# Inverse square roots through logarithm and exponential, one table set behind the recurrent stage, a split first layernorm and a 512-column first sweep

### What does this kernel compute?

```python
def _layernorm(x, axis=-1, eps=1e-05):
    m = jnp.mean(x, axis=axis, keepdims=True)
    v = jnp.var(x, axis=axis, keepdims=True)
    return (x - m) / jnp.sqrt(v + eps)
...
    h = relu(einsum('ts,bsh->bth', adj, x @ Wg0 + bg0))
    h = relu(einsum('ts,bsh->bth', adj, h @ Wg1 + bg1))
    for p in range(1, MAX_SKIP + 1):          # four sweeps, windows of p nodes
        nw = Tv // p
        wins = h[:, :nw * p, :].reshape(Bv * nw, p, Hd)
        last = _lstm_last(Wih[p - 1], Whh[p - 1], bih[p - 1], bhh[p - 1], wins)
        idx = jnp.arange(nw) * p + (p - 1)
        h = h.at[:, idx, :].set(last.reshape(Bv, nw, Hd))
...
        # one step of _lstm_last
        g = x_t @ Wih.T + h @ Whh.T + bias
        i, f, gg, o = jnp.split(g, 4, axis=-1)
        c = sigmoid(f) * c + sigmoid(i) * tanh(gg)
        h = sigmoid(o) * tanh(c)
```

### Which lines change?

Inverse roots are taken on ScalarE as exp(-0.5 * ln(var + eps)), except that of the second layernorm's first group, which stays a power on GpSimd. Table sets are loaded by name: one with tanh ahead of the recurrent stage, one with ln and exp ahead of and behind it. The first layernorm normalises group 0 on VectorE and group 1 on ScalarE, as scale and bias, and two later evacuations of PSUM are moved from ScalarE to VectorE. Sweep one has one step of 512 columns per group, with a bank for each gate, and the order of the units follows. The cell with a forget gate is formed by three VectorE operations in place of two. ScalarE takes all gates of a unit and then the tanh of its cell, for every unit. Three warming matmuls are dropped.

```diff
...
-KEEP_WARM = 9
+KEEP_WARM = 6
...
-    STEPS = [(1, 0, h * GRP // 2, GRP // 2, P) for h in range(2)]
-    STEPS += [(p, s, 0, GRP, P // p) for p in range(2, SKIPS + 1) for s in range(p)]
+    STEPS = [(p, s, P // p) for p in range(1, SKIPS + 1) for s in range(p)]
     LAST = len(STEPS) - 1
 
-    UNITS = [(0, 0), (1, 0), (0, 1), (2, 0), (1, 1)]
-    UNITS += [unit for k in range(3, LAST + 1) for unit in ((k, 0), (k - 1, 1))] + [(LAST, 1)]
+    UNITS = [(0, 0), (0, 1), (1, 0)]
+    UNITS += [unit for k in range(2, LAST + 1) for unit in ((k, 0), (k - 1, 1))] + [(LAST, 1)]
...
-            return bank(g, 2 * (k % 2) + q // 2)[:, (q % 2) * SLOT:(q % 2) * SLOT + width(k)]
-
-        def gate_banks(k):
-
-            return ((SLOT_I, SLOT_G), (SLOT_O,) if STEPS[k][1] == 0 else (SLOT_F, SLOT_O))
+            if STEPS[k][0] == 1:
+                return bank(g, gates_of(k).index(q))
+            return bank(g, 2 * ((k + 1) % 2) + q // 2)[:, (q % 2) * SLOT:(q % 2) * SLOT + width(k)]
+
+        def opens_bank(k, q):
+            return STEPS[k][0] == 1 or q == SLOT_I or q == (SLOT_F if STEPS[k][1] else SLOT_O)
...
-            inverse_roots(0)
             for g in range(G):
                 spread_even_nodes(g)
-            inverse_roots(1)
+            pool.wait_ge(S["var_ok"], 1)
+            nc.gpsimd.tensor_tensor(rstd[:, 1, 0, :], var_eps[:], mhalf[:], ALU.pow).then_inc(S["powered_ok"], 1)
...
-                pe.wait_ge(S["ax1_ok"], g + 1)
+            for g, ready in enumerate(("ax1v_ok", "ax1_ok")):
+                pe.wait_ge(S[ready], 1)
                 project(bank(g, 3), ax1[:, g, :], wg0, start=False).then_inc(S["h1_mm"], 1)
...
+            load_set = nc.scalar.preload_act_table_set
+            load_set("natural_log")
             act.wait_ge(S["ones_ok"], 1)
-            activation(table_in[:, 0:1], ones[:, 0:1], ACT.Ln)
             act.wait_ge(S["s_early"], 16)
             activation(log_adj[:], adj, ACT.Ln, bias=eps_col[:]).then_inc(S["logadj_ok"], 1)
-            activation(table_in[:, 1:2], ones[:, 0:1], ACT.Exp)
+            load_set("natural_log_exp_and_others")
...
-            evacuate(ax1, 2, "ax1_mm", "ax1_ok")
+
+            def inverse_root(j, g, n):
+
+                act.wait_ge(S["mv_ok"], G * j + g + 1)
+                activation(log_var[:, j, g, :], moments[:, j, g, :, 1], ACT.Ln,
+                           bias=ln_eps[:, 0:1] if j == 2 else ln_eps[:, 1:2]).then_inc(S["root_ok"], 1)
+                act.wait_ge(S["root_ok"], n)
+                activation(rstd[:, j, g, :], log_var[:, j, g, :], ACT.Exp, scale=-0.5).then_inc(S["rstd_ok"], 1)
+
+            inverse_root(0, 0, 1)
+            inverse_root(0, 1, 2)
+            act.wait_ge(S["x1shift_ok"], 1)
+            for b in range(GRP):
+                activation(tile(x1[:, 1, :], b), tile(bank(1, 1), b), ACT.Identity, bias=x1_shift[:, b:b + 1],
+                           scale=rstd[:, 0, 1, b:b + 1]).then_inc(S["x1s_ok"], 1)
+            act.wait_ge(S["ax1_mm"], 2)
+            copy(ax1[:, 1, :], bank(1, 2)).then_inc(S["ax1_ok"], 1)
             evacuate(h1, 3, "h1_mm", "h1_ok", ACT.Relu)
             evacuate(ah1, 0, "ah1_mm", "ah1_ok")
...
+            act.wait_ge(S["h2_mm"], 1)
+            activation(h_all[:, batches(0), :], by_batch(bank(0, 1)), ACT.Relu).then_inc(S["h2_ok"], 1)
+            load_set("exp_and_others")
+
+
+            def gates(k, g):
+                p, s = STEPS[k][:2]
+                for q in gates_of(k):
+                    act.wait_ge(S["l_gate"], banks_until(k, g, q))
+                    m = activation(gate_out(k, g, q), gate_at(k, g, q), ACT.Tanh, scale=0.5 if p == 1 else 0.25,
+                                   bias=gate_bias[:, p - 1, q:q + 1])
+                    if q == SLOT_G:
+                        m.then_inc(S["l_ig"], 1)
+                    if q == SLOT_F:
+                        m.then_inc(S["l_f"], 1)
...
-            first_gate(*UNITS[0])
-            other_gates(*UNITS[0])
-            for n, unit in enumerate(UNITS):
-                after = UNITS[n + 1:n + 2]
-                for u in after:
-                    if ahead(n) or first_early(unit, u):
-                        first_gate(*u)
-                    if ahead(n):
-                        other_gates(*u)
+            for unit in UNITS:
+                gates(*unit)
                 squash(*unit)
-                for u in after:
-                    if not ahead(n) and not first_early(unit, u):
-                        first_gate(*u)
-                    if not ahead(n):
-                        other_gates(*u)
+            load_set("natural_log_exp_and_others")
...
             keep_x2T(0)
+            inverse_root(1, 1, 3)
             three_x2(0)
             relu_h1(0)
             keep_x2T(1)
             three_x2(1)
             relu_h1(1)
             keep_n2(1)
-            load_table(ACT.Sqrt)
-            root_of(2, 0)
+            inverse_root(2, 0, 4)
             keep_x3T(0)
-            root_of(2, 1)
-            load_table(ACT.Exp)
+            inverse_root(2, 1, 5)
             keep_queries(0)
             exponentials(0)
             exponentials(1)
             keep_pT(0)
-            load_table(ACT.Sqrt)
             keep_pT(1)
-            root_of(3, 0)
+            inverse_root(3, 0, 6)
             result(0)
-            root_of(3, 1)
+            inverse_root(3, 1, 7)
             result(1)
...
+            def minus_mean(j, g, out):
+
+                return v.scalar_tensor_tensor(out=out, in0=moments[:, j, g, :, 0], scalar=-1.0, in1=rstd[:, j, g, :],
+                                              op0=ALU.mult, op1=ALU.mult)
+
+            for g in range(G):
+                dve.wait_ge(S["r1_mm"], g + 1)
+                moments_of(0, g, tiles(bank(g, 1)))
+            dve.wait_ge(S["rstd_ok"], 1)
+            for b in range(GRP):
+                if b == 2:
+                    dve.wait_ge(S["rstd_ok"], 2)
+                    minus_mean(0, 1, x1_shift[:]).then_inc(S["x1shift_ok"], 1)
+                normalise_tile(0, 0, b, tiles(bank(0, 1)), x1[:, 0, :]).then_inc(S["x1_ok"], 1)
+            dve.wait_ge(S["ax1_mm"], 1)
+            v.tensor_copy(ax1[:, 0, :], bank(0, 2)).then_inc(S["ax1v_ok"], 1)
+            dve.wait_ge(S["h2_mm"], 2)
+            v.tensor_scalar(h_all[:, batches(1), :], by_batch(bank(1, 1)), 0.0, None, ALU.max).then_inc(S["h2v_ok"], 1)
...
             def new_cell(k, g):
-                w = width(k)
-                now, cell = gate_t[:, g, k % 2], gate_t[:, g, (k + 1) % 2, SLOT_S, 0:w]
-                dve.wait_ge(S["l_act"], nth(k, g))
+                w, cell = width(k), cell_of(k, g)
+                i, gg, f = [gate_out(k, g, q) for q in (SLOT_I, SLOT_G, SLOT_F)] if STEPS[k][1] else \
+                    [gate_out(k, g, q) for q in (SLOT_I, SLOT_G)] + [None]
+                dve.wait_ge(S["l_ig"], nth(k, g))
                 if STEPS[k][1] == 0:
-                    v.scalar_tensor_tensor(out=cell, in0=now[:, SLOT_I, 0:w], scalar=1.0, in1=now[:, SLOT_G, 0:w],
+                    v.scalar_tensor_tensor(out=cell, in0=i, scalar=1.0, in1=gg,
                                            op0=ALU.add, op1=ALU.mult).then_inc(S["l_cell"], 1)
                     return
-                done(v.scalar_tensor_tensor(out=uw[:, g, :, 0:w], in0=now[:, SLOT_F:SLOT_I + 1:2, 0:w], scalar=1.0,
-                                            in1=now[:, SLOT_G:SLOT_S + 1, 0:w][:, ::-1, :],
+                v.scalar_tensor_tensor(out=input_gated[:, g, 0:w], in0=i, scalar=1.0, in1=gg,
+                                       op0=ALU.add, op1=ALU.mult)
+                dve.wait_ge(S["l_f"], nth_with_f(k, g))
+                done(v.scalar_tensor_tensor(out=cell_kept[:, g, 0:w], in0=f, scalar=1.0, in1=cell_of(k - 1, g),
                                             op0=ALU.add, op1=ALU.mult))
-                v.scalar_tensor_tensor(out=cell, in0=uw[:, g, 0, 0:w], scalar=0.5, in1=uw[:, g, 1, 0:w],
+                v.scalar_tensor_tensor(out=cell, in0=cell_kept[:, g, 0:w], scalar=0.5, in1=input_gated[:, g, 0:w],
                                        op0=ALU.mult, op1=ALU.add).then_inc(S["l_cell"], 1)
...
-            new_cell(*UNITS[0])
-            for n, unit in enumerate(UNITS):
-                if ahead(n):
-                    new_cell(*UNITS[n + 1])
+            for unit in UNITS:
+                new_cell(*unit)
                 new_h(*unit)
                 if unit == UNITS[-2]:
                     dve.wait_ge(S["r2_mm"], 1)
                     moments_of(1, 0, tiles(bank(0, 2)))
-                if not ahead(n) and n + 1 < len(UNITS):
-                    new_cell(*UNITS[n + 1])
...
```

More of the change, by code:

```diff
@@ L99, in build @@
         warm = sb("warm", [P, BANK], BF16)
-        table_in = sb("table_in", [P, 2])
         eps_col = sb("eps_col", [P, 1])
@@ L160, in build @@
         gate_t = sb("gate_t", [P, G, 2, 5, SLOT])
-        uw = sb("uw", [P, G, 2, SLOT])
+        input_gated = sb("input_gated", [P, G, SLOT])
```

(115 more changed lines are left out.)

### What did one profiled run look like?

One profiled execution on the slowest core, in us unless ns is written; L12 is line 12 of the kernel. 1 busy time (PEld: TensorE's weight loads), 2 busy tenths in 40 slices (PEclk: granted clock), 3 DMA queues, 4 the chain that ended last, 5 costly groups with the idle time before them and its releaser, 6 DMA issues.

```text
span 122.0 us, 1827 instructions; the slowest of 8 cores (121.3 to 122.0 us)
## 1 busy us (share of the span) xinstructions
PE 109.2 (90%) x649; PEld 84.3 (69%) x649; DVE 71.9 (59%) x242; ACT 66.8 (55%) x176; POOL 14.2 (12%) x39
## 2 busy tenths in 40 slices
PE   5999997999999979999989979989799997899910
PEld 1399573597795858779889879967658763486700
DVE  1837896999900154384465653656883069668670
ACT  4068724021156795956777786774135462746770
POOL 6941000002400040230000000000330000000000
PEclk9999999999999999999999999999999999999996
DMA  4599950000000000000000000000000000000013
GB/s 91 148 329 315 334 193 0 3 0 0 0 0 5 0 3 0 0 0 0 0 0 5 0 0 0 0 5 0 0 0 3 0 0 0 0 5 0 0 51 121
DMA packets 2312, 4.91 MB, mean 40 GB/s; under 512 B 512, under 2 KB 896, under 8 KB 2304
## 3 DMA queue, kind: packets, MB, share of 16 engines
q1 hardware_dynamic: 2016, 4.74, 12.2%
q10 hardware_dynamic: 288, 0.07, 0.3%
HBM read 4.28 MB, written 0.52 MB: 39 GB/s over the span
## 4 chain that ended last, share of the span: by engine, by line
PE 64%; DVE 19%; ACT 12%; issue 2%; ACTq 0%
PE ps L538 22%; PE ps L373 11%; PE ps L385 6%; ACT gate_t L749 5%; PE ps L500 3%; DVE stats L988 3%; ACT tanh_c L769 2%; PE ps L649 2%; PE ps L629 2%; PE ps L394 2%; DVE uw L1030 2%; PE ps L560 2%; PE ps L600 2%; PE ps L432 1%; PE ps L527 1%
## 5 line engine op out<-in xcount | busy, mean ns | idle before, releaser
L749 ACT ACTIVATE gate_t<-ps,gate_bias 128x128 f32<-128x128 f32 (+2 forms) x78 | 26.7, 410 | 7.5 <-PE ps L538 7.3
L538 PE MATMUL ps<-hid,lw 128*128 128x128 f32 (+2 forms) x96 | 15.2, 306 | 0.5 <-DVE hid L1043 0.5
L538 PEld LDWEIGHTS ps<-hid,lw 128*128 128x128 f32 x96 | 13.5, 191 | 1.4 <-DVE hid L1043 0.9
L538 PE MATMUL ps<-h_all,lw 128*128 128x256 f32 x52 | 12.3, 389 | 0.8 <-DVE h_all L1043 0.7
L538 PEld LDWEIGHTS ps<-h_all,lw 128*128 128x128 f32 x52 | 9.6, 189 | 3.8 <-DVE h_all L1043 1.6
L769 ACT ACTIVATE tanh_c<-gate_t 128x256 f32<-128x256 f32 (+2 forms) x22 | 7.7, 356 | 6.1 <-DVE gate_t L1033 5.0
L1027 DVE SCALAR_TENSOR_TENSOR gate_t<-gate_t 128x256 f32<-128x256 f32 (+2 forms) x10 | 3.9, 393 | 11.7 <-ACT gate_t L749 11.7
L342 POOL TENSOR_TENSOR rstd<-var_eps,mhalf 128x4 f32<-128x4 f32 x4 | 4.2, 1040 | 56.0 <-DVE var_eps L996 56.0
L385 PE MATMUL ps<-warm 128*128 128x512 bf16 x23 | 8.0, 511 | 1.5 <-DVE warm L877 1.5
L1030 DVE SCALAR_TENSOR_TENSOR uw<-gate_t 128x256 f32<-128x256 f32 (+2 forms) x12 | 6.0, 496 | 5.5 <-ACT gate_t L749 5.5
L538 PE MATMUL ps<-h_quads,lw 128*128 128x128 f32 x60 | 7.9, 278 | 0.8 <-DVE h_quads L1043 0.7
(11 more groups left out here) (194 smaller groups left out, 203.8 us busy)
## 6 DMA issues: line engine op xcount, KB each, us to landing
lw<-lstm_w SPq DMA_DIRECT2D x3, 512.0 KB, 10.6
wl<-late SPq DMA_DIRECT2D x1, 704.0 KB, 9.2
xT<-xt SPq DMA_DIRECT2D x2, 256.0 KB, 4.3
x<-xn SPq DMA_DIRECT2D x1, 512.0 KB, 10.2
out<-o_s SPq DMA_DIRECT2D x2, 256.0 KB, 2.2
we<-early SPq DMA_DIRECT2D x1, 256.0 KB, 5.5
lw<-lstm_w SPq DMA_DIRECT2D x1, 256.0 KB, 5.7
rb<-row_bias SPq DMA_DIRECT2D x1, 192.0 KB, 5.4
```

The costliest lines, as they stand in the source:

```text
L538: m = mm(gate_at(k, g, q), lw[:, mat, q, :], h, start=opens and q == gates[0], stop=True, skip_group_check=True)
L749: return activation(gate_t[:, g, k % 2, q, 0:w], gate_at(k, g, q), ACT.Tanh, scale=0.5 if p == 1 else 0.25, bias=gate_bias[:, p - 1, q:q + 1])
```

### How fast was the old version?

| | before |
|---|---|
| time, median of 3 runs | 123.92 us (123.76 to 124.18) |
| profiled execution: its time | 124.0 us |
| profiled execution: its span | 122.0 us (cores 121.3 to 122.0) |
| granted TensorE clock, mean per core | 0.984 to 0.997 |
| busy: PE, DVE, ACT, POOL | 109.2, 71.9, 66.8, 14.2 us |
| chain that ended last | PE 64%, DVE 19%, ACT 12% |
| PE busy in 51 to 82 us | 28.94 of 31.00 us |

### What happened to the run time?

The kernel now needs 2.7% less time.

| | before | after |
|---|---|---|
| time, median of 4 runs each | 124.00 us (123.76 to 124.18) | 120.61 us (120.36 to 121.07) |
| ratio, 95% interval | | 0.9732 (0.9698 to 0.9766) |
| span of the profiled execution | 122.0 us | 118.6 us |
| busy: PE, DVE, ACT, POOL | 109.2, 71.9, 66.8, 14.2 us | 106.9, 71.4, 66.6, 11.6 us |

The kernel is 3.4 us faster; 122.2 us was forecast, in a range of 121.2 to 123.4.

What follows compares the result with a forecast made beforehand. TensorE was taken as nearly always busy, so gains could come only from its waits for a layernorm or a cell. The terms summed to -1.7 us, so about 122.2 us, range 121.2 to 123.4.

Steps and rivals of the forecast that it cites:

- the order on ScalarE: Sweep four: with no gate of the next unit ahead of the cell's tanh, about 0.13 us a unit goes idle, +0.5 us.
- the split cell: Later cells: half the gating runs beside the forget gate, taking 0.15 to 0.25 us from each stall, about -0.5 us.
- Sweep one at 512 columns: Recurrent stage: sweep one at 512 columns leaves no half-width steps to wait for, -0.5 us.
- The load of 1.28 us ahead of the first gate: Route to slower: load between second relu and first gate costs its full 1.28 us; part of a case giving about 124.5 us.
- The first layernorm: First layernorm: small activations replace the power, ScalarE takes one group; last tile ready about 0.7 us earlier, -0.7 us.
- The three dropped warming matmuls: Ahead of the first layernorm's last tile: three fewer give back 0.65 us, so nothing holds up that layernorm's gain.
- The second group's root of the second layernorm: Behind the recurrent stage: this root comes 0.5 us sooner, -0.3 us after TensorE's queue.
- The load ahead of the queries: Ahead of the first queries: the 1.28 us table load goes, but transposes in front of the scores allow only -0.3 us.
- The exponential in place of the reciprocal: Last layernorm: an exponential for a reciprocal costs +0.1 us.

### Why was the prediction wrong?

The direction was right (faster, with a chance of 0.85), the size was half: 1.7 us forecast, 3.4 us measured. By kernels with parts put back, each compared by its ratio to the kernel before that was timed beside it (1% is 1.24 us), the gain divides into 1.2 us from the order on ScalarE and the split cell together, 0.7 us from sweep one, and 1.5 us from everything outside the recurrent stage. The first of these is the main cause of the missing part: the forecast set a loss of 0.5 us for the order against a gain of 0.5 us for the cell, so zero.

**The step that failed: ScalarE's order in sweep four, priced as a loss of 0.5 us.** The argument was that taking all gates of a unit and then its cell's tanh leaves ScalarE idle for 0.13 us a unit. It is idle there: 0.42 us stand before each such tanh. But its units still follow each other every 1.79 us (their gates start at 73.38, 75.17, 76.95 and 78.74 us), which is what TensorE takes for a unit (its matmuls over hid start at 72.73, 74.52 and 76.31 us), so nothing is lost. The argument missed the other side. With the next unit's first gate ahead of the tanh, ScalarE waits for TensorE with a cell that is ready, so the tanh comes later, and with it the hidden state for which TensorE will wait. Put back alone, this order made the changed kernel 0.5 us slower (ratio 0.9776, 0.9755 to 0.9797, against 0.9732, 0.9698 to 0.9766), and sweep four 9.71 us instead of 9.10. The two intervals just touch; the 0.61 us of the stretch, in which nothing else differs, is the firmer number, as sweep four took 9.71 us in all four profiled kernels that take the gate ahead. So the order was a gain, and the sign of the term was wrong. The rows were there to read in the timeline of the kernel before (the second and the fourth are the next unit's gate, taken ahead):

```profile
73.36 0.29 DVE L1033 SCALAR_TENSOR_TENSOR gate_t<-uw 128x128 f32<-128x128 f32 x1
73.80 0.37 ACT L749 ACTIVATE gate_t<-ps,gate_bias 128x128 f32<-128x128 f32 x1 [0.72 <-PE ps L538]
74.07 0.30 ACT L769 ACTIVATE tanh_c<-gate_t 128x128 f32<-128x128 f32 x1
...
75.50 0.37 ACT L749 ACTIVATE gate_t<-ps,gate_bias 128x128 f32<-128x128 f32 x1 [0.61 <-PE ps L538]
```

The cell is ready at 73.65 us, the gate waits for TensorE until 73.80, and the tanh starts at 74.07. The Trainium skill (PSUM — Partial Sum Buffer, Engine vs sequencer instructions) states that the ScalarE queue is strict FIFO; the trace agrees, as that tanh did not pass the waiting gate.

**The split cell: its size depends on the order.** The forecast took 0.15 to 0.25 us from each stall of TensorE at the end of a sweep, about 0.5 us. Beside the old order on ScalarE that is near: with both the order and the joined cell put back the ratio was 0.9827, and with the order alone put back 0.9776, so the split gave 0.6 us. Beside the new order it is too small: put back alone, the joined form cost 1.2 us (ratio 0.9830), of which 0.81 us in sweeps two and three, 0.25 us in sweep four and 0.16 us behind it. The two stalls at the ends of sweeps two and three shrank as forecast, from 0.61 to 0.36 us and from 0.69 to 0.52 us, 0.42 us together. The rest of sweeps two and three came from two places in sweep three, where TensorE starts on a hidden state 0.26 and 0.15 us later with the joined form, and that of sweep four from one wait of 0.31 us near its end. In between the joined form costs nothing: in sweep four ScalarE stood 0.56 us before each tanh instead of 0.42, yet TensorE began its matmuls over hid every 1.79 us with either form (73.95, 75.74 and 77.53 us with the joined one). Counting only the longest waits left the shorter ones out.

**The two are not independent.** With both put back the kernel took 122.19 us, no more than with the joined cell alone (122.09 us, timed beside it). By the length of the recurrent stage in the traces, the new order is worth 0.71 us with the split cell and 0.11 us with the joined one. In the other direction, with the gate taken ahead sweep four takes 9.71 us with either form of the cell, as the tanh stands behind the gate and not behind the cell; with the new order the split gives 0.25 us there. A sum of separate terms cannot show that. Why the order gives so little with the joined cell, 0.36 us in sweep four and 0.24 us lost again behind it, stays open.

**Sweep one at 512 columns** was forecast at -0.5 us, and is worth 0.7 us by two kernels that differ in it and in the banks and the order of units that go with it (ratios 0.9881 and 0.9827). The wait of 0.67 us for half-width hidden states went; one of 0.42 us came. The load of 1.28 us ahead of the first gate was the forecast's route to a slower kernel; it starts at 39.21 us, 0.13 us before TensorE starts the first gate's matmul, and by 42.19 us ScalarE has waited for TensorE again, for 0.17 us, so it cost nothing that the trace shows.

**The first layernorm** was forecast at -0.7 us. From the projection ahead of it (27.04 and 27.13 us) to the first gate matmul (39.70 and 39.34 us) the traces show 12.66 us before and 12.21 us after, so 0.45 us. Group 1's last tile did come 0.6 us earlier, at 33.01 us for 33.59, but TensorE could not use all of it. Group 0's last tile came from VectorE at 32.11 us, and TensorE was done with that group only 0.3 us earlier than before, counted from the projection. Behind it came group 1, which takes TensorE 1.12 us where it had been 1.27 us, so only 0.15 us more was gained. The forecast went by the last tile alone and left out this work in front of it. The three dropped warming matmuls, said to give back 0.65 us, give nothing: with nine of them the kernel took 120.66 us against 120.61 (ratios 0.9726 and 0.9732).

**Behind the recurrent stage.** The second group's root of the second layernorm gave 0.28 us by the distance between matmuls around it, as forecast (0.3); no run put it back alone. The load ahead of the queries was forecast at 0.3 us, since the transposes bound the scores; put back, it cost 0.5 us timed (0.2 to 0.9) and 0.6 us in front of the scores, so that bound was drawn too tight. The exponential in place of the reciprocal, forecast to cost 0.1 us at the last layernorm, costs 0.02 us by the traces (from the second group's last moments to its first result 1.06 us for 1.04). Everything outside the recurrent stage is worth 1.5 us (1.2 to 1.8), against 1.2 forecast.

### What carries over to other kernels?

In a queue that runs in order, work taken ahead to fill a gap must be ready before what it is put in front of: if its wait names the engine that is the bottleneck, it delays the very chain that feeds that engine. Price an engine's idle time only against the period of the engine that sets the pace. Price a shorter dependent chain at every place where that engine runs out of other work, the short waits too, and nowhere else: the units in between kept their 1.79 us here. Where two edits meet in one loop, run them apart and together before adding them up.

### What did the runs show of the hardware?

A table load takes 1.28 us on ScalarE and the next instruction starts 0.02 us behind it: the load at 101.73 us is followed by an activation at 103.03 us. The Trainium skill (ScalarE: Activation LUTs, What ACT_TABLE_LOAD costs) gives about 1.28 us for the load and 1.38 us more for a drain; the first figure agrees, and no drain shows in these traces.

The logarithm over 128x4 takes 0.30 us and the exponential right behind it 0.20 us. The logarithm has its bias from a tile and the exponential has none. The same section of the Trainium skill adds about 93 ns for each such pointer operand, and the trace agrees with its 0.10 us, though the two also differ in their function.

On VectorE one operation over two products at 128 columns took 0.42 us, and two operations 0.29 us each (the first row is of the joined form, the others of the split one):

```profile
77.42 0.42 DVE L1035 SCALAR_TENSOR_TENSOR uw<-gate_t 128x256 f32<-128x256 f32 x1 [0.48 <-ACT gate_t L788]
...
75.82 0.29 DVE L1035 SCALAR_TENSOR_TENSOR input_gated<-gate_t 128x128 f32<-128x128 f32 x1 [0.25 <-ACT gate_t L789]
76.08 0.29 DVE L1038 SCALAR_TENSOR_TENSOR cell_kept<-gate_t 128x128 f32<-128x128 f32 x1
```

The joined form is less work, but all of it stands behind the forget gate, and of the split form only 0.29 us does. The operation that adds the two products follows in both.
